# GpSimd FP4 division: contiguous fp16 words and strided reads in place of the reverse, with new engine orders

## The diff under test

The division takes the same 16 values of every block with the same inverse, and stores the same words at the same addresses. Only the order in which it walks through them is another: before, the innermost loop was the run of 4 values, read from consecutive fp32 words and written as fp16 at a distance of one row of blocks (64 elements at 1024 columns), with the block's inverse held; now the innermost loop is the block, so that fp16 words are written one after the other, the fp32 values are read with a step of 4 elements, and the inverses are read one after the other. The order strings of all five queues are also new.

```diff
--- before.py
+++ after.py
@@ -74,51 +74,50 @@
 
 SP_ORDER = """
 load_x*2 load_wq load load_ctx load_wk load_gates load_mask load*2 load_wv load load_wo load turn load turn load*2 turn load
-turn*2 load turn load*2 turn*2 load turn load turn load*3 turn load turn*7
+turn*2 load turn load turn load*2 turn*2 load turn load*2 turn*2 load*2 turn*6
 """
...
POOL_ORDER = """
-x_rstd*2 w_upper w_divide w_fine w_upper w_divide w_fine w_upper w_divide w_fine w_upper w_divide w_fine w_upper w_divide
-w_fine spread_inverses*2 w_upper*2 w_divide w_fine ffn_rstd spread_inverses ffn_rstd x_divide w_upper w_divide w_fine
-x_rescale w_divide ffn_rstd w_fine spread_inverses w_upper x_divide*2 x_rescale w_divide w_fine ffn_rstd w_upper x_rescale
-x_divide h_divide x_rescale w_divide h_divide w_fine h_rescale w_upper h_rescale h_divide h_rescale w_upper w_divide w_upper
-w_divide w_upper h_divide w_divide h_divide add_down h_rescale w_fine w_upper w_fine*2 w_upper w_fine w_divide w_fine
-w_upper add_down w_fine w_divide h_divide h_rescale w_fine w_upper w_divide add_down w_divide h_rescale h_divide w_fine
-w_divide h_divide h_rescale add_down h_rescale h_divide h_rescale h_divide add_down*2 h_rescale h_divide h_rescale add_down
-h_divide add_down h_rescale
+x_rstd*2 w_upper w_divide w_fine w_upper w_divide w_upper w_fine w_divide w_fine w_upper w_divide w_fine w_upper w_divide
+w_fine spread_inverses*2 w_upper w_divide w_upper w_fine ffn_rstd spread_inverses x_divide ffn_rstd x_rescale w_divide
+x_divide spread_inverses ffn_rstd w_fine x_rescale w_upper x_divide w_upper w_fine w_divide x_rescale ffn_rstd w_divide
+w_upper x_divide w_fine x_rescale h_divide w_divide h_rescale w_fine h_divide w_upper h_divide w_upper w_divide h_rescale
+w_divide h_rescale h_divide w_upper w_fine h_divide w_upper w_fine h_rescale add_down w_divide w_upper w_divide w_fine
+add_down h_divide h_rescale w_fine w_upper w_fine w_divide h_divide w_upper w_divide w_fine w_divide w_fine h_rescale*2
+h_divide add_down w_upper add_down w_divide w_fine h_divide h_rescale*2 h_divide add_down*2 h_rescale h_divide h_rescale
+add_down h_divide add_down h_rescale
 """
...
@@ -280,13 +279,9 @@
 
             return a[:, 0:n].rearrange("p (c b l) -> p c b l", c=BLOCK, l=RUNS)
 
-        def by_place(a, n):
-
-            return a[:, 0:n].rearrange("p (c l b) -> p c b l", c=BLOCK, l=RUNS)
-
         def per_block(small, n):
 
-            return small[:, 0:n // FP4_BLOCK].unsqueeze(1).unsqueeze(3).broadcast_to([P, BLOCK, n // FP4_BLOCK, RUNS])
+            return small[:, 0:n // FP4_BLOCK].unsqueeze(1).unsqueeze(2).broadcast_to([P, BLOCK, RUNS, n // FP4_BLOCK])
 
         def places(a, n):
 
@@ -316,7 +311,8 @@
             pool.wait_ge(qu["inverted"], k + 1)
             if k >= 2:
                 pool.wait_ge(taken, k - 1)
-            nc.gpsimd.tensor_tensor(by_place(qu["word"][:, k % 2], n), blocked(src, n),
+            nc.gpsimd.tensor_tensor(qu["word"][:, k % 2, 0:n].rearrange("p (c l b) -> p c l b", c=BLOCK, l=RUNS),
+                                    blocked(src, n).rearrange("p c b l -> p c l b"),
                                     per_block(qu["inverse"][:, k % DEPTH], n), ALU.mult).then_inc(qu["divided"], 1)
 
         def code(act, qu, k, codes, n):
```

More of the change, by code:

```diff
@@ L76 @@
 load_x*2 load_wq load load_ctx load_wk load_gates load_mask load*2 load_wv load load_wo load turn load turn load*2 turn load
-turn*2 load turn load*2 turn*2 load turn load turn load*3 turn load turn*7
+turn*2 load turn load turn load*2 turn*2 load turn load*2 turn*2 load*2 turn*6
 """
 PE_ORDER = """
[L80 to L85, removed]
+turn_x*3 query turn_x query*2 key query key query key query key query scores query scores value turn_p*4 scores*2 weigh_v
+turn_inverses turn_p*2 scores turn_p*2 scores project_out turn_p weigh_v turn_p*2 turn_inverses turn_p scores project_out
+scores turn_p weigh_v turn_inverses turn_p project_out turn_p turn_fx turn_p turn_inverses weigh_v gate_up turn_fx
+project_out gate_up*2 turn_fx gate_up*2 turn_fx gate_up*3 turn_h gate_up*2 turn_h gate_up down gate_up down gate_up turn_h
+gate_up turn_h gate_up down gate_up turn_h down gate_up turn_h gate_up turn_h gate_up*2 down gate_up down gate_up turn_h
+gate_up down turn_h gate_up down turn_h down turn_h down turn_h down*2
 """
@@ L88 @@
 x_normal*2 xt_copy x_normal xt_copy x_normal xt_copy q_copy xt_copy w_coarse q_copy w_code q_copy tanh_gates q_copy w_coarse
[L89 to L96, removed]
+q_copy w_code w_coarse q_copy k_copy w_code q_copy w_coarse exps q_copy w_code exps*2 v_copy exps p_copy w_coarse p_copy
@@ new lines @@
+w_code exps*2 p_copy inverses_copy exps*2 p_copy exps*3 w_coarse exps p_copy inverses_copy ffn_normal w_code p_copy exps*2
+x_code p_copy inverses_copy exps ffn_normal exps p_copy fx_hi w_code x_code w_coarse inverses_copy ffn_normal silu fx_hi
+x_code w_coarse w_code w_coarse ffn_normal silu fx_hi w_code x_code silu fx_hi w_coarse h_code w_code silu h_code h_hi
+h_code w_coarse silu w_coarse w_code h_hi w_code h_code silu w_coarse h_code down_copy w_coarse w_code down_copy w_code
+w_coarse silu h_hi h_code h_hi silu w_code w_coarse h_code down_copy w_coarse w_code h_hi w_code down_copy silu h_hi h_code
@@ L97 @@
+w_coarse h_hi silu w_code h_code down_copy h_code silu down_copy h_hi silu h_code down_copy h_hi down_copy h_code h_hi*3
 """
 DVE_ORDER = """
-x_stats*2 x_moments*2 x_stats*2 x_moments*2 w_peak w_inverse w_level mask_bias w_hi constants w_peak w_lo w_inverse w_peak
+x_stats*2 x_moments*2 x_stats*2 x_moments*2 w_peak w_inverse mask_bias w_level w_hi constants w_peak w_lo w_inverse w_peak
 w_inverse w_level w_hi w_lo w_peak w_level w_inverse maxima*2 sums maxima w_peak maxima sums w_hi w_inverse sums p_copy w_lo
-sums p_copy w_level maxima w_hi maxima w_lo maxima w_level maxima sums p_copy sums*2 inverses w_hi sums maxima p_copy
@@ L102 @@
[L102 to L111, removed]
+sums w_level p_copy maxima w_hi inverses maxima w_lo maxima w_level maxima p_copy sums*3 maxima w_hi sums w_lo p_copy maxima
@@ new lines @@
+attention_out inverses w_peak maxima w_inverse maxima w_peak attention_residual p_copy w_peak p_copy attention_out maxima
+inverses w_peak x_scales maxima w_level attention_residual w_hi maxima w_lo attention_out p_copy maxima x_level w_inverse
+x_scales attention_residual inverses p_copy fx_lo w_level x_level w_hi attention_out x_scales w_peak w_lo w_inverse fx_lo
+w_peak x_level attention_residual w_inverse w_level gated w_hi x_scales w_lo w_peak fx_lo w_level x_level w_hi gated w_lo
+h_scales w_inverse fx_lo h_scales h_level gated h_scales w_level w_hi w_lo w_peak w_inverse h_lo w_peak w_inverse h_level*2
@@ new lines @@
+gated h_scales w_level gated w_hi h_scales w_inverse h_level w_lo h_lo w_inverse w_level h_level w_hi w_peak w_lo w_peak
+gated h_scales w_inverse w_level w_hi w_lo h_lo w_level w_peak gated w_peak h_scales h_lo w_inverse h_level w_hi w_lo
+w_inverse w_level h_level w_hi w_lo gated w_level h_lo h_scales w_hi w_lo w_level h_lo h_level w_inverse w_hi gated w_lo
+h_scales h_lo w_level gated h_level h_scales w_hi w_lo h_level gated h_scales h_lo h_level h_lo gated h_scales h_level h_lo
+result h_lo result h_lo result*2
```

## What the kernel has to compute

```python
def fp4_quant_dequant(x):                       # BLOCK = 16
    xb = x.reshape(shape[:-1] + (shape[-1] // BLOCK, BLOCK))
    scale = jnp.maximum(jnp.max(jnp.abs(xb), axis=-1, keepdims=True) / 6.0, 1e-12)
    xn = xb / scale
    q = _GRID[jnp.searchsorted(_MID, jnp.abs(xn))] * jnp.sign(xn) * scale
    return q.reshape(shape)

def fp4_linear(x, w):
    return jnp.einsum('bsk,nk->bsn', fp4_quant_dequant(x), fp4_quant_dequant(w))

x = x + tanh(g_xattn[0]) * attention(layernorm(x), ctx, mask, w_q, w_k, w_v, w_o)
n = layernorm(x)
x = x + tanh(g_ffn[0]) * fp4_linear(silu(fp4_linear(n, w_gate)) * fp4_linear(n, w_up), w_down)
```

## Baseline

| | before |
|---|---|
| time, median of 3 runs | 240.16 us (237.1 to 240.66) |
| the profiled execution: its own time, its span | 240.16 us, 238.4 us (core 1) |
| cores: shortest and longest span | 231.7 us, 238.4 us |
| PE (TensorE) busy | 189.9 us (80%) |
| GpSimd (POOL) busy | 169.0 us (71%) |
| VectorE (DVE) busy | 133.1 us (56%) |
| ScalarE (ACT) busy | 90.0 us (38%) |
| mean granted TensorE clock, core 1 | 0.833 |

### One profiled run, no edit

One profiled execution on the slowest core, in us unless ns is written; L12 is line 12 of the kernel. 1 busy time (PEld: TensorE's weight loads), 2 busy tenths in 40 slices (PEclk: granted clock), 3 DMA queues, 4 the chain that ended last, 5 costly groups with the idle time before them and its releaser, 6 DMA issues.

```text
span 238.4 us, 3071 instructions; the slowest of 8 cores (231.7 to 238.4 us)
## 1 busy us (share of the span) xinstructions
PE 189.9 (80%) x984; PEld 105.0 (44%) x984; DVE 133.1 (56%) x249; ACT 90.0 (38%) x221; POOL 169.0 (71%) x146
## 2 busy tenths in 40 slices
PE   0399939887899721999998996997905959999994
PEld 0289826455655421544443442442403434455451
DVE  0522644899999755847647736296166356031442
ACT  2363033667848543443433322402414241223210
POOL 1436687881183999698999799989999985455600
PEclk9999985999999985688888886788875886888888
DMA  5998999278224422913600434348223335000022
GB/s 159 273 314 201 293 267 225 66 146 177 51 41 98 78 63 55 173 21 88 89 14 33 88 75 101 69 88 140 59 44 63 72 68 112 0 0 0 3 88 88
DMA packets 54080, 24.32 MB, mean 102 GB/s; under 512 B 37296, under 2 KB 52144, under 8 KB 53552
## 3 DMA queue, kind: packets, MB, share of 16 engines
q1 hardware_dynamic: 54064, 24.12, 44.2%
HBM read 14.42 MB, written 1.05 MB: 65 GB/s over the span
## 4 chain that ended last, share of the span: by engine, by line
POOL 43%; PE 26%; issue 13%; DVE 6%; DMA 5%; ACT 4%; SPq 1%; POOLq 0%; DVEq 0%; ACTq 0%
POOL w_word L319 23%; PE ps L695 10%; POOL early L319 9%; PE ps L669 5%; DMA w_raw<-w_all_dram 5%; POOL early L345 4%; PE ps L392 3%; PE ps L644 3%; PE ps L608 2%; POOL w_upper L503 2%; PE ps L627 2%; POOL w_size L513 2%; POOL x L537 1%; ACT probabilities L758 1%; ACT w_word L737 1%
## 5 line engine op out<-in xcount | busy, mean ns | idle before, releaser
L319 POOL TENSOR_TENSOR w_word<-w_raw,w_inverse 128x1024 f16<-128x1024 f32 (+2 forms) x18 | 79.7, 4426 | 4.1 <-DVE w_inverse L854 3.7
L669 PE MATMUL ps<-wgu,fx_hi 128*128 128x512 f16 (+1 forms) x192 | 64.2, 422 | 0.0
L695 PE MATMUL ps<-wd,projections 128*128 128x512 f16 x132 | 38.2, 451 | 4.1 <-ACT keys L803 2.6
L737 ACT ACTIVATE w_word<-w_word 128x1024 f16<-128x1024 f16 (+2 forms) x18 | 17.7, 986 | 61.9 <-POOL w_word L319 61.9
L669 PE MATMUL ps<-wgu,fx_lo 128*128 128x512 f16 (+1 forms) x96 | 40.6, 423 | 0.0
L669 PEld LDWEIGHTS ps<-wgu,fx_hi 128*128 128x128 f16 x192 | 21.2, 111 | 23.6 <-issue 19.7
L319 POOL TENSOR_TENSOR early<-probabilities,h_inverse 128x512 f16<-128x512 f32 (+1 forms) x12 | 28.1, 2339 | 3.4 <-DVE h_inverse L312 3.2
L695 PEld LDWEIGHTS ps<-wd,projections 128*128 128x128 f16 x132 | 14.5, 112 | 25.1 <-issue 22.2
L392 PE MATMUL ps<-ident,probabilities 128*128 128x128 f32 x80 | 14.1, 310 | 13.2 <-ACT probabilities L713 10.6
L392 PE MATMUL ps<-ident,early 128*128 128x128 f32 x60 | 11.5, 323 | 15.9 <-DVE projections L964 8.1
L846 DVE TENSOR_REDUCE w_peak<-w_raw 128x64 f32<-128x1024 f32 (+2 forms) x18 | 20.0, 1110 | 6.7 <-DMA w_raw<-w_all_dram 5.1
(11 more groups left out here) (81 smaller groups left out, 284.3 us busy)
## 6 DMA issues: line engine op xcount, KB each, us to landing
w_raw<-w_all_dram SPq DMA_DIRECT2D x30, 256.0 KB, 4.4
projections<-proj_dram SPq DMA_DIRECT2D x2, 1024.0 KB, 10.7
early<-proj_dram SPq DMA_DIRECT2D x2, 1024.0 KB, 10.3
x<-x_dram SPq DMA_DIRECT2D x2, 512.0 KB, 6.2
out_dram<-xn SPq DMA_DIRECT2D x4, 256.0 KB, 2.0
w_raw<-w_all_dram SPq DMA_DIRECT2D x4, 192.0 KB, 3.4
context<-ctx_t_dram SPq DMA_DIRECT2D x1, 256.0 KB, 10.9
context<-mask_dram SPq DMA_DIRECT2D x1, 256.0 KB, 11.2
```

The lines of the kernel that those rows point to most:

```text
L319: nc.gpsimd.tensor_tensor(by_place(qu["word"][:, k % 2], n), blocked(src, n), per_block(qu["inverse"][:, k % DEPTH], n), ALU.mult).then_in ...
L669: last = nc.tensor.matmul(ps[:, bank, 0:n * P], a[:, t, c, :], wgu[:, side, u0:u0 + n, part, c], start=(c == 0 and first), stop=(c == DC - ...
L695: last = nc.tensor.matmul(down_bank(i), a[:, t, u0 + u, :], units[:, :, part, u], start=(u == 0 and a is ht_hi and part == 0), stop=(u == ...
L737: nc.scalar.activation(word, word, ACT.Copy, scale=GRID / UNIT).then_inc(wqu["coded"], 1)
```

## Timing with the edit

The kernel now needs 16.9% less time.

| | before | after |
|---|---|---|
| median of all 12 runs | 240.17 us (236.83 to 241.45) | 207.57 us (198.22 to 213.43) |
| ratio of undisturbed runs | 1 | 0.8307 (95% interval 0.8211 to 0.8404) |
| profiled execution: its own time, its span | 240.16 us, 238.4 us (core 1) | 198.22 us, 196.4 us (core 2) |
| the profiled executions, core 2 of both: span, granted clock | 231.7 us, 0.902 | 196.4 us, 0.957 |

The kernel became 17% faster. Core 2 is compared most: it is undisturbed in both traces, with the shortest span of before and the longest of after, so the differences on it are rather too small than too large.

The account below looks back on a forecast made before the run. GpSimd was taken to set the pace, with 77 us of divisions on the chain; a quarter less gives 19 us, half counted: 240.2 - 9.5 = 230.7 us, range 221 to 242 us.

Parts of the forecast that it names:

- What bounds the kernel: GpSimd, busy in nearly every slice from about 90 to 185 us; weights' division 55 us of the chain, activations' 22 us.
- The price of the division: GpSimd's division of 1024 columns: half of the walk's surcharge goes, 4820 ns to 3.6 us, a quarter less.
- The yardstick: GpSimd's rescaling (2.3 ns a column) and addition (2.5 ns), two-input operations without a step, set against the division's 4.7 ns.
- the whole surcharge: About 2.3 ns of each column in GpSimd's division, paid for fp16 words written far apart in runs of four.
- How much of the division's gain reaches the end: Of 19 us saved on the chain's 77 us of division, about 9.5 us were counted at the kernel's end.
- TensorE's three clearest waits: TensorE idle 7.7 us for GpSimd's rescaling, 5.2 us for spread inverses, 8.1 us in one VectorE wait; 21 us in all.
- the half: Only half of the 19 us counted, about 9.5 us, as TensorE has feed-forward matmuls to execute and new orders shift stages.
- The risk named: GpSimd's 16-byte-step read costs more than the scattered write: division 5.4 us, kernel 249 us; slower by over 2%: 0.14.
- The new orders: New queue orders shift which stage stands behind which; named beside the halving, without a size of their own.

## Review

### Why the forecast had the direction right and the size wrong

The forecast was 230.7 us, with 221 to 242 us as the range; undisturbed runs took 198.2 to 198.6 us, and the median of all 12 runs was 207.57 us, so the whole result lies below the range.

**The main cause.** GpSimd's division wrote its fp16 words in runs of four, at a distance of 128 bytes for 1024 columns, and that scattered write was more than half of its time: with the words written one after the other (which puts them in another order, so that only the time counts), and reads and inverse as before, 1024 columns took 2008 ns instead of 4820. The change removes the scattered write, brings a strided read and takes 2879 ns. With the new walk alone and every engine in its old order the kernel took 202.84 us against 236.01 us of the kernel before on the same chip; with the new orders alone it took 233.38 us. Both together took 198.22 us. So 33 of the 38 us between 236.0 and 198.2 us come from the walk, and about 5 us from the orders on top of it.

**What bounds the kernel: right.** The forecast said that GpSimd sets the pace from about 90 to 185 us, and that the chain of waits spends a third of the span in its divisions. With the old walk put back for the weights alone, GpSimd was busy for 29.7 us longer, and cores 0 to 3 ended 25 us later by the median (219.9 against 194.8 us).

**The price of the division: the mechanism right, the size of the strided read wrong.** The forecast took 2.3 ns of each column as the price of the old walk and supposed that half of it, about 1200 ns for 1024 columns, would stay as the price of the strided read: 3.6 us in all, a quarter less. Measured: 2879 ns, 40% less. The strided read, with its step of 16 bytes, cost 517 ns (2879 against 2362 ns with plain reads). This is the term that was mis-sized. The yardstick under it, the rescaling and the addition at 2.3 and 2.5 ns a column, fits the new walk: its form with plain reads takes 2.3 ns a column at 1024 columns, and 1270 ns at 512, where the addition takes 1273 ns. It doesn't fit the old walk, which held one inverse for four values: that form with near writes takes 2.0 ns a column. So the scattered write cost 2.75 ns a column, more than the whole surcharge that the forecast saw, and the inverses read one after the other take 354 ns back. The Trainium skill, "GPSIMD Engine Reference", section "Performance pitfalls for Q7 kernels", puts a read with a step of more than 8 bytes at about 2.9 cycles an element instead of 1.9, half as much again. Here the direction agrees, but with 22% more (2879 against 2362 ns) the measurement is lower, and the measurement decides.

**How much of the division's gain reaches the end: wrong, and the larger miss.** The forecast took a quarter of the chain's 77 us of division, 19 us, and then counted only half of it, 9.5 us, because TensorE's three clearest waits for this road came to 21 us and its own matmuls had to be executed still. No row stood behind the half, as 19 us are already less than 21. The runs showed a far smaller loss. With the new walk alone GpSimd's busy time on core 2 fell by 41.9 us (168.6 to 126.7) and the end moved by 30.8 us (231.7 to 200.9), 74% of it; with the new orders as well it was 35.3 us (to 196.4) for 42.1 us. The three waits weren't the ceiling either, for two reasons. First, the same road ends in other rows too: on that core TensorE's idle time fell from 53.3 to 27.1 us, that is by 26.2 us, while the three rows, 24.5 us there, gave 17.3 us of it. The rest was in waits on copies of partial sums (4.0 to 1.3 us), on a further pass of low parts (3.7 us to nothing), and on copies and exponentials of the attention (5.4 to 1.0 us), while the wait at the start grew by 1.6 us. Second, TensorE's own work got shorter by 9.1 us (178.4 to 169.3 us for the same 984 matmuls), and 26.2 + 9.1 = 35.3 us. By the durations below the shorter work comes from the clock, which was less often low.

The clock part is read from TensorE's matmuls themselves. Groups of line 695 (691 after), core 2, before and then after (durations in ns: min/median/max):

```profile
L695 PE MATMUL ps<-wd,projections x132: 376/379/634, 137.4 to 228.0; 128*128 128x512 f16 x132
```

```profile
L691 PE MATMUL ps<-wd,projections x132: 376/379/407, 126.1 to 192.7; 128*128 128x512 f16 x132
```

The median is 379 ns in both, but before, the longest took 634 ns and the mean was 413 ns; after, the longest took 407 ns and the mean was 379 ns. This group gave 3.8 of the 9.1 us (34.1 to 30.3). On core 2 the mean granted clock rose from 0.902 to 0.957; before, in the feed-forward part eight of the span's 40 slices had a part of their time at 1.2 GHz, nearly all with or just behind slices in which TensorE stood idle for a part of the time; after, three had. The Trainium skill, "TensorE: Matmul & The Clock Gate", section "What's actually happening", says that the clock is halved by idleness and that activity releases it. The trace agrees: the clock rose while TensorE's idle time fell by 26.2 us.

The forecast's own sum with the measured price and without the half comes close: on core 2 of before the chain spends 32% of 231.7 us, 74 us, in divisions, and 40% of that is 30 us; the walk alone moved that core by 30.8 us, and the orders by 4.5 us more. That the two agree within 1 us is partly luck, as the chain also takes other ways once the divisions are short: after the change they are 19% of 196.4 us, 37 us, where 60% of 74 us would be 44 us.

**The risk named: did not occur.** The forecast's way to a slower kernel was that a read with a step of 16 bytes costs GpSimd more than the scattered write. The read's step cost 517 ns for 1024 columns, the scattered write 2812 ns.

**The new orders: rightly small.** The forecast gave them no term of their own. Alone they brought 2.6 us, and 4.6 us on top of the new walk, each from single undisturbed runs.

The traces show no sign that GpSimd and VectorE slowed each other less after the change: VectorE's reduction of a weight chunk takes 1110 ns before and 1111 ns after, its busy time on core 2 is 132.9 and 133.7 us, and GpSimd's addition takes 1275 and 1273 ns.

Why a microsecond in the activations' divisions cost less at the end (about 7 us for 11.7 us) than one in the weights' (25 us for 29.7 us) stays open. The trace of after points one way, without showing it: of the weights' 47.7 us of division 27 us are on the chain that ended last, of the activations' 23.1 us only about 10 us.

### What to carry to other kernels

When an elementwise operation on GpSimd must change a layout, try it with its writes next to each other and let the reads take the step: a scattered fp16 write cost 2.6 to 2.9 ns a word here, a 16-byte read step 0.5 ns. Where the chain of waits runs for a long stretch through one saturated engine, the chain's share is a better first estimate of the gain than the idle rows of the engine that it feeds: those rows are split over many releasers, and an engine that waits less can also be granted a higher clock. This ends when another engine takes over the chain: with GpSimd's busy time down from 114.1 to 105.9 us the end came only 2.7 us earlier, and TensorE had 75% of the chain. A price taken from neighbouring operations holds only for the same way of reading: 2.3 ns a column fits the division that reads a new inverse for every value, and is too high for the one that holds it (2.0 ns).

### What the runs showed of the hardware

- GpSimd, multiplication of fp32 by fp32 into fp16, 128x1024: 2008 ns with all streams near and a held inverse, 2362 ns with a new inverse for every value, 2879 ns with values also read at a step of 16 bytes, 4820 ns with a held inverse, near reads and words written 128 bytes apart.
- The price of the scattered write showed no clear dependence on the distance: 2.63 and 2.88 ns a word at 64 bytes, 2.75 ns at 128 bytes. Words in long runs at a distance were not measured.
- The form with the innermost run of only four values and a held inverse (2008 ns) was faster than the form with an innermost run of 64 and inverses that change with every value (2362 ns).
